# Expert activation of an attention + MoE kernel moved from ScalarE to VectorE, with b1·W2 folded into b2

## What was changed

The hidden activation goes from four ACT instructions to one DVE instruction that takes max(u, -b1) over all 512 columns, u being the product with W1 without its bias. Since relu(u + b1) = max(u, -b1) + b1, the remaining b1·W2 is a constant row per expert; it is formed in the opening by 32 matmuls (b1 as a broadcast stationary operand, in two halves through `ps_hid`) and added to b2, and the sum is stored to the table that the slots read. For that, W2, b1 and b2 are loaded on chip once into space of `probs[1]`, whose first use waits until the store has landed. The order of the early moves also changes: the tables are laid out before the zeroing of the second part.

```diff
-EARLY_MOVES = {0: [("zero", 1)], 2: [("tables",)], 4: [("zero", 2)]}
+EARLY_MOVES = {0: [("tables",)], 2: [("zero", 1)], 4: [("zero", 2)]}
...
-    return out + [("zero", 0), ("k_transpose", 0)] + [("q_transpose", 0, t) for t in range(T)]
+    return out + [("fold", 0), ("zero", 0), ("k_transpose", 0), ("fold_bias", 0), ("fold_bias", 1), ("fold_stored",)] + [("q_transpose", 0, t) for t in range(T)]
...
+        w2_all = probs[1][:, 0:E * F]
+        fold = probs[1][:, E * F:E * (F + D)]
+        b1_all = sb("b1_all", [P, E * FC])
...
 (SyncE)
+            def fold_loads():
+                for dst, src in ((b1_all[:, :], b1t), (w2_all, w2t.rearrange("p c d -> p (c d)")),
+                                 (fold.rearrange("p (e d) -> p e d", e=E), b2.unsqueeze(0).broadcast_to([P, E, D]))):
+                    sp.dma_start(dst, src).then_inc(fold_in, 16)
...
-                sp.dma_start(both[:, :, F:F + D], b2.unsqueeze(0).broadcast_to([P, E, D])).then_inc(w2_b2_made, 16)
+            def fold_store():
+                sp.wait_ge(fold_made, 2)
+                sp.dma_start(w2_b2.rearrange("p (e c) -> p e c", e=E)[:, :, F:F + D],
+                             fold.rearrange("p (e d) -> p e d", e=E)).then_inc(fold_stored, 16)
...
-                    sp.wait_ge(w2_b2_made, 32)
+                    sp.wait_ge(w2_b2_made, 16)
+                    sp.wait_ge(fold_stored, 16)
...
 (ScalarE)
+                if n == 1 and k == 0:
+                    act.wait_ge(fold_stored, 16)
...
-            def hidden(s):
-                m = s - H_LAG
-                if not 0 <= m < NSLOT:
-                    return
-                act.wait_ge(hid_full, m + 1)
-                for c in range(FC):
-                    last = nc.scalar.activation(hT[m % T_RING][:, c * P:(c + 1) * P], ps_hid[:, c * P:(c + 1) * P],
-                                                ACT.Relu, bias=w1_t[m % W_RING][:, F + c:F + c + 1])
-                last.then_inc(hid_free, 1)
...
 (TensorE)
+            def fold_bias(half):
+                pe.wait_ge(fold_in, 48)
+                if half:
+                    pe.wait_ge(fold_made, half)
+                for e in range(E // 2):
+                    for c in range(FC):
+                        at = (half * E // 2 + e) * FC + c
+                        last = nc.tensor.matmul(ps_hid[:, e * D:(e + 1) * D], b1_all[:, at:at + 1].broadcast_to([P, P]),
+                                                w2_all[:, at * D:(at + 1) * D], start=(e == 0 and c == 0), stop=(c == FC - 1),
+                                                skip_group_check=True)
+                last.then_inc(fold_full, 1)
...
                     if m >= 1:
                         pe.wait_ge(hid_free, m)
+                    else:
+                        pe.wait_ge(fold_made, 2)
...
 (VectorE)
+            def fold_bias(half):
+                v = fold[:, half * F:(half + 1) * F]
+                dve.wait_ge(fold_in, 48)
+                dve.wait_ge(fold_full, half + 1)
+                V.tensor_tensor(v, v, ps_hid[:, :], ALU.add).then_inc(fold_made, 1)
+
+            def hidden(s):
+                m = s - H_LAG
+                if not 0 <= m < NSLOT:
+                    return
+                dve.wait_ge(hid_full, m + 1)
+                b1 = w1_t[m % W_RING][:, F:F + FC].unsqueeze(2).broadcast_to([P, FC, P])
+                V.scalar_tensor_tensor(hT[m % T_RING][:, :].rearrange("p (c t) -> p c t", c=FC), b1, -1.0,
+                                       ps_hid[:, :].rearrange("p (c t) -> p c t", c=FC), ALU.mult, ALU.max).then_inc(hid_free, 1)
...
                 elif part == "slot":
                     slot(item)
+                    hidden(*a)
```

More of the change, by code:

```diff
@@ L333, in build_program @@
         w1_b1_made, w2_b2_made = sem("w1_b1_made"), sem("w2_b2_made")
+        fold_in, fold_full = sem("fold_in"), sem("fold_full")
+        fold_made, fold_stored = sem("fold_made"), sem("fold_stored")
         zeroed, zero_made = [sem(f"zeroed{i}") for i in range(len(PARTS))], sem("zero_made")
@@ L518, in _ @@
                     tables()
+                elif part == "fold":
+                    fold_loads()
+                elif part == "fold_stored":
+                    fold_store()
                 elif part == "picks":
@@ L677, in _ @@
                     gap_exponent(*a)
-                elif part == "slot":
-                    hidden(*a)
         @block.tensor
@@ L881, in _ @@
                     rank_rows(item)
+                elif part == "fold_bias":
+                    fold_bias(*a)
                 elif part == "slot":
```

## The computation

```python
xn = layernorm(x)
x = x + attn(xn) + ffn(xn)

def attn(x):
    q, k, v = rope(rms_norm(x @ w_q)), rope(rms_norm(x @ w_k)), x @ w_v
    s = tanh(q @ k.T / sqrt(8) / 50) * 50            # causal
    return softmax(s) @ v @ w_o

def ffn(t):
    top_v, top_i = top_k(t @ Wr.T + br, 2)           # of 8 experts
    weight = softmax(top_v)
    h = relu(einsum("bsd,efd->bsef", t, W1) + b1)
    o = einsum("bsef,edf->bsed", h, W2) + b2
    return layer_norm(t + sum_over_picks(weight * o), gamma, beta)
```

## The kernel as it stood

| | us | share of span |
|---|---|---|
| median of 2 runs (940.13 to 945.93) | 943.03 | |
| profiled execution, time | 940.71 | |
| profiled execution, span | 939.0 | |
| PE busy | 768.2 | 82% |
| DVE busy | 710.7 | 76% |
| ACT busy | 757.8 | 81% |
| POOL busy | 471.5 | 50% |

### One profiled run, no edit

One profiled execution on the slowest core, in us unless ns is written; L12 is line 12 of the kernel. 1 busy time (PEld: TensorE's weight loads), 2 busy tenths in 40 slices (PEclk: granted clock), 3 DMA queues, 4 the chain that ended last, 5 costly groups with the idle time before them and its releaser, 6 DMA issues.

```text
span 939.0 us, 20705 instructions
## 1 busy us (share of the span) xinstructions
PE 768.2 (82%) x7024; PEld 532.7 (57%) x7024; DVE 710.7 (76%) x2067; ACT 757.8 (81%) x1068; POOL 471.5 (50%) x629
## 2 busy tenths in 40 slices
PE   2665699878978779998899999989999899885753
PEld 2522356656655556676666666666677676662321
DVE  6698978868558476776878789684858879779596
ACT  3296868768979678897899999989989989687890
POOL 1037843358888863443557667654444535334220
PEclk9577789889989889999999999999999999897795
DMA  6991143435565555555576757756566758650121
GB/s 169 353 302 39 44 121 102 116 95 164 158 165 168 157 153 161 152 148 139 155 211 186 214 153 227 209 163 186 162 207 200 226 171 238 184 182 9 49 87 45
DMA packets 110520, 149.51 MB, mean 159 GB/s; under 512 B 15744, under 2 KB 60928, under 8 KB 110416
## 3 DMA queue, kind: packets, MB, share of 16 engines
q1 hardware_dynamic: 101552, 129.95, 48.8%
q0 software_dynamic: 8864, 18.24, 5.5%
HBM read 115.68 MB, written 37.19 MB: 163 GB/s over the span
## 4 chain that ended last, share of the span: by engine, by line
PE 32%; DVE 24%; ACT 16%; POOL 14%; issue 9%; DMA 4%; SPq 1%; DVEq 0%
POOL rows_in L599 7%; PE ps_hid L848 7%; ACT probs L626 6%; PE ps_misc L836 6%; PE ps_y L715 6%; ACT probs L634 5%; ACT hT L660 4%; POOL probs L576 4%; PE ps_score L700 3%; POOL rows_out L607 2%; PE ps_misc L723 2%; PE ps_misc L775 2%; PE ps_misc L830 2%; DVE xn_half L1219 1%; DMA rows_out<-o_row,xs 1%
## 5 line engine op out<-in xcount | busy, mean ns | idle before, releaser
L626 ACT ACTIVATE probs<-ps_score 128x1024 f32<-128x1024 f32 x320 | 326.0, 1057 | 58.9 <-PE ps_score L700 58.6
L576 POOL TENSOR_SCALAR_AFFINE_SELECT probs<-probs 128x512 f32<-128x512 f32 (+1 forms) x320 | 182.6, 595 | 252.8 <-ACT probs L634 252.2
L634 ACT ACTIVATE probs<-probs 128x2048 f32<-128x2048 f32 (+1 forms) x128 | 302.8, 2366 | 1.5
L660 ACT ACTIVATE hT<-ps_hid,w_t 128x128 f32<-128x128 f32 x596 | 173.8, 400 | 78.8 <-PE ps_hid L848 77.2
L607 POOL DMA_INDIRECT rows_out<-o_row,xs x149 | 150.4, 1009 | 135.9 <-DVE o_row L1175 107.7
L715 PE MATMUL ps_y<-probs,v_aug 128*32 128x512 f32 (+3 forms) x2048 | 179.3, 471 | 24.9 <-POOL probs L576 24.7
L848 PE MATMUL ps_hid<-xsT,w_t 128*128 128x128 f32 x1192 | 166.9, 285 | 9.1 <-ACT hT L660 6.2
L836 PE MATMUL ps_misc<-w_t,hT 128*128 128x128 f32 x1192 | 166.2, 285 | 2.6 <-DVE o_row L1171 2.6
L836 PEld LDWEIGHTS ps_misc<-w_t,hT 128*128 128x128 f32 x1192 | 159.0, 206 | 3.6 <-DVE o_row L1171 3.1
L848 PEld LDWEIGHTS ps_hid<-xsT,w_t 128*128 128x128 f32 x1192 | 153.1, 201 | 11.9 <-issue 8.7
L700 PE MATMUL ps_score<-qT,kT 64*128 64x512 bf16 (+3 forms) x1024 | 120.6, 318 | 46.7 <-ACT probs L626 41.3
(11 more groups left out here) (125 smaller groups left out, 863.8 us busy)
## 6 DMA issues: line engine op xcount, KB each, us to landing
w_t<-w_b SPq DMA_DIRECT2D x149, 320.0 KB, 3.5
w_t<-w_b SPq DMA_DIRECT2D x149, 258.0 KB, 3.1
rows_in<-w_t SPq DMA_DIRECT2D x38, 258.0 KB, 4.3
xs<-rows_in SPq DMA_DIRECT2D x149, 64.5 KB, 3.1
space<-rows_out SPq DMA_DIRECT2D x16, 512.0 KB, 4.8
x_res<-in_x SPq DMA_DIRECT2D x16, 256.0 KB, 3.8
out<-xn_half SPq DMA_DIRECT2D x16, 256.0 KB, 2.8
rows_out<-o_row,xs POOLq DMA_INDIRECT x149
```

Of the source, the lines that this page charges most:

```text
L576: nc.gpsimd.affine_select(out=part, in_=part, compare_op=ALU.is_ge, fill=0.0, base=0, pattern=[[0, n] for n in part.shape[1:-1]] + [[1, P] ...
L626: nc.scalar.activation(probs[g % 2][:, k * SLOT:(k + 1) * SLOT], ps_score[(SLOTS * g + k) % 2][:, :], ACT.Tanh, scale=1.0 / (CAP * HD ** 0 ...
L634: nc.scalar.activation(v, v, ACT.Exp, scale=CAP).then_inc(exp_done, 1)
L660: last = nc.scalar.activation(hT[m % T_RING][:, c * P:(c + 1) * P], ps_hid[:, c * P:(c + 1) * P], ACT.Relu, bias=w1_t[m % W_RING][:, F + c ...
```

## A guess before measuring

No single engine was taken as the limit in the dense slots: TensorE and ScalarE, each at 93%, lean on each other. From 943 us, plus 12 for the opening, minus 5 net won, it forecast 950 us, 922 to 982.

## Timing with the edit

Run time went up by 5.3%.

The changed kernel took 994.26 us (991.07 to 997.44, 2 runs) against 943.03 us: a ratio of 1.0534, 95% interval 1.0485 to 1.0583. It is slower by 51 us. The profiled execution took 997.44 us, its span is 995.7 us.

What follows compares the result with a forecast made beforehand.

Steps and rivals of the forecast that it cites:

- no difference by 2%: Whole kernel: a time within 2% of the kernel before, chance 0.49, against faster 0.2 and slower 0.31.
- VectorE's room from 480 to 800 us: Densest slots: VectorE, busy 250.1 of 320 us, has slack and rises to about 298 with the activations.
- charged 15 us for banks: Slots: VectorE also drains both ps_misc banks in order; banks freed later hold up TensorE's transposes and slots, 15 us.
- the 5 us that the forecast had the activation win in all: Slots: net gain from moving the activation, about 20 us of waits back less 15 us charged.
- 20 won: Slots: of 41.3 us TensorE waited for ScalarE ahead of the scores, about 20 us come back.
- VectorE as the bound that starves TensorE: Dense slots: VectorE, at 93%, starves TensorE through two ps_misc banks, stretching 500 us by 4 to 5%, near 978 us.
- 12 us for the products of b1 and W2: Opening, between transposes of k and q: 32 products at 7.1 to 13.7 us plus two adds, about 12 us unhidden.
- the loads had landed, as forecast: Opening: the loads for the fold should land before the chain reaches it at 37 us.
- The price of the operation: Each slot: one 512-column VectorE operation from PSUM, estimated 0.68 us, 101 us for 149 slots.

## Looking back

### Why the prediction was wrong

The forecast was 950 us in a range of 922 to 982 us, no difference by 2%; the kernel took 994.26 us against 943.03 us.

**Main cause.** The hidden activation was put on VectorE in stretches in which VectorE had hardly any room. In the half of each sequence in which it normalises, rotates and splits q and k of the next one (the stretches of preparations), VectorE was busy 349.3 of 393.2 us before, summed over the slots' part of the run; the change added 47.6 us of work there on balance, and these stretches took 435.6 us. In the other halves it was busy 217.3 of 366.4 us; 43.7 us more work left them at 370.6 us. With only the activations of these full stretches moved (77 of 149) and the row b1·W2 left out, the kernel before went from 945.03 to 973.17 us; with only the other 72 moved, it took 946.21 us. The same operation, in nearly the same number, cost 28 us in one place and nothing that can be measured in the other. ScalarE was as busy in the full stretches (352.8 of 393.2 us), but a kernel that only relieved ScalarE did not shorten them (401.5 us). What no run parted is how much comes from VectorE's load as such and how much from the place of hT in its order, behind the norm of q and k: no kernel had hT earlier in the order or a second buffer for the hidden product.

**The step that failed: room taken from an average, and with it a wait that had no term.** The forecast took VectorE's room from 480 to 800 us as one piece, 250 of 320 us busy and 298 with the activations, as full as TensorE, and charged 15 us for banks that VectorE would drain later. Those 320 us hold some six stretches of each kind, and over the slots' part of the run VectorE was busy 89% of the one kind and 59% of the other. The slack stood in the stretches that did not need it, and was not carried over. In place of the 5 us that the forecast had the activation win in all (20 won, 15 charged), the full stretches alone grew by 42.4 us.

TensorE's time shows where the charge was missing. Its waits for VectorE ahead of the two banks rose from 73.3 to 88.7 us in all, 15.4 us, as charged; that is partly luck, since they rose to 85.9 us in the kernel that only relieved ScalarE. Nothing stood in the sum for the single buffer of the hidden product, `ps_hid`, which TensorE overwrites only when hT has been taken from it: its waits there rose from 8.8 to 38.0 us. Nothing stood there for slower matmuls either: TensorE's busy time rose from 768.2 to 795.7 us, and the matmuls of the fold are 8.7 us of that. The forecast did name VectorE as the bound that starves TensorE, but through the two banks, over 500 us of slots, and put it at 978 us and thought it the less likely case. Slots began from 128 to 834 us, over 706 us; its own 4 to 5% of that is 28 to 35 us.

**The gain was mis-sized too.** The forecast counted on 20 of the 41.3 us in which TensorE waited for ScalarE ahead of the scores. With ScalarE's four activations a slot made one of 512 columns, without the bias, and nothing added to any other engine, 74 us of ScalarE's busy time went away and the kernel took 937.87 us against 945.03, 7 us less. In the changed kernel the wait did fall by 17.5 us, to 23.8 us, but a wait that falls is not time won: TensorE's wait for hT rose from 6.2 to 37.0 us.

**The fold was somewhat cheaper than forecast.** The forecast said 12 us for the products of b1 and W2 in the opening, with nothing to hide them. With the fold in place and the activation left on ScalarE, the kernel took 952.45 us against 945.03, a ratio of 1.0085 (1.0056 to 1.0114), 5 to 11 us. The chain of the changed kernel shows 10.2 us between the transposes of k and the copy of q; the loads had landed, as forecast.

**The price of the operation was right.** Taken as 681 ns from an add of 512 columns out of PSUM, it measured 683 ns, 101.8 us in all.

**The parts do not add up by themselves.** Fold, the 77 and the 72 activations alone give 0.85 + 2.93 + 0.16 = 3.9%, and all together 5.3%, some 14 us more. The difference has a place in the traces: with only the 77 moved, the stretches outside the preparations shrank from 366.4 to 354.2 us, most likely since ScalarE was relieved; with all 149 moved they were 370.6 us, and with only the 72 moved 370.1 us. So the 72 cost nothing against the kernel before, but they use up what ScalarE's relief gave. The stretches of preparations were the same with 77 and with 149 moved, 436.0 and 435.6 us.

**What TensorE's clock added.** In a stretch of preparations of the changed kernel TensorE stood 3.10 us for hT and 1.81 us for a row sum; its eight hidden matmul records took 1.84 us after the first wait and 1.06 us in the slot before. These rows give, for the time before, in and after that wait, the busy time of PE, PEld, DVE, ACT and POOL, then the granted clock:

```profile
583.00:592.90 9.90, 9.90 (x88) 7.69 (x87) 8.51 (x27) 6.54 (x6) 5.25 (x8) 1.00 0.56 160
592.90:596.00 3.10, 0.09 (x1) 0.00 (x0) 3.00 (x8) 2.81 (x2) 0.44 (x1) 1.00 0.76 231
596.00:598.00 2.00, 1.91 (x12) 1.72 (x16) 0.70 (x4) 0.00 (x0) 1.32 (x2) 0.58 0.42 99
```

The granted clock fell from 1.00 to 0.58 behind the wait, so that most of those 2 us ran at 1.2 in place of 2.4 GHz. The whole stretch was granted 0.89; in the kernel before, the same stretch was granted 1.00. The page "TensorE: Matmul & The Clock Gate" of the Trainium skill, section "What's actually happening", says that the array's clock is set by how busy it has lately been and is halved when it was not. By that rule, part of a wait can be paid again in slower matmuls, and this trace agrees: 1.84 us against 1.06 us, right behind the 3.10 us wait. Over all stretches of preparations the mean granted clock fell from 0.96 to 0.91, and of the 42.4 us 19.4 are TensorE's longer busy time (342.6 to 362.0 us) and 23.0 its longer idle time. No run held the clock up, so what the stretches would take without its falls stays open.

### What to carry to other kernels

Before work moves to an engine that looks idle a quarter of the time, cut the trace at the period of the schedule and read the busy share stage by stage: here 76% over the run was 89% in one half of each sequence and 59% in the other, and only the other half could take more. In a stretch that an engine nearly fills, the time grows nearly as much as the work it is given (42.4 us for 47.6 us here), and the relief of the other engine counts for what an experiment says, not for its share (74 us of ScalarE were worth 7 us). Where an activation may run on either of two engines, the choice can be made by its place in the order; here the better place cost nothing, and won nothing either (946.21 against 945.03 us). A buffer that two engines share has to be in the sum of waits: the single `ps_hid` held the largest new one.

### What the runs showed of the hardware beside this

The two rotary products of 320 columns, which read both inputs from SBUF, averaged 503 ns each before and 776 ns in the changed kernel, 14.8 and 23.6 us in all, with nothing of them changed. From 598.58 us of the changed kernel they ran like this, on DVE and on POOL:

```profile
598.58 2.26 DVE L1024 TENSOR_TENSOR qk_b<-qk,sin 128x320 f32<-128x320 f32 x2
```

```profile
598.63 1.86 POOL L597 TENSOR_SCALAR_AFFINE_SELECT probs<-probs 128x512 f32<-128x512 f32 x3
```

Two products took 2.26 us together while POOL masked beside them, against 0.81 us for the pair in the opening. Of the 32 products of the changed kernel 22 ran beside a mask, 910 ns each on average, and the other ten took 480 ns; before, only two ran beside a mask. The page "SBUF — State Buffer" of the Trainium skill, section "SBUF: two separate sides", says that VectorE and GpSimd take a shared pair of ports in turn, whole instructions at a time, when VectorE reads two inputs from SBUF and the GpSimd instruction reads SBUF too. By that rule a product waits for a mask, and the trace fits it: 910 against 480 ns. No run here took the mask away. It matters little to the sum: another group, the add of the rows to o_row, got faster by nearly as much (55.0 to 47.2 us).
